# Row maxima over 64 queries of two heads and scores of one head, both in 64x64 TensorE tiles

**Profiler page.** One profiled execution on the slowest core, in us unless ns is written; L12 is line 12 of the kernel. 1 busy time (PEld: TensorE's weight loads), 2 busy tenths in 40 slices (PEclk: granted clock), 3 DMA queues, 4 the chain that ended last, 5 costly groups with the idle time before them and its releaser, 6 DMA issues.

```text
span 269.7 us, 6324 instructions
## 1 busy us (share of the span) xinstructions
PE 248.7 (92%) x2312; PEld 115.3 (43%) x2325; DVE 224.5 (83%) x312; ACT 216.3 (80%) x518; POOL 125.9 (47%) x260
## 2 busy tenths in 40 slices
PE   5675899999999999998999998999999999999996
PEld 5342556533444242334443344346433522444384
DVE  3843899999999999999999999999999889722152
ACT  1699889897998798998887889884758798899821
POOL 8575557497899441073330854624204333424130
PEclk9999999999999999999999999999999999999999
DMA  7627062432124101202125501101110320232114
GB/s 233 202 62 160 17 136 62 100 77 64 22 60 102 38 4 23 60 19 63 22 50 152 154 6 22 40 19 22 22 21 2 79 52 11 58 108 71 23 41 134
DMA packets 49102, 17.62 MB, mean 65 GB/s; under 512 B 43120, under 2 KB 48560, under 8 KB 49072
## 3 DMA queue, kind: packets, MB, share of 16 engines
q1 hardware_dynamic: 48384, 16.43, 25.2%
q10 hardware_dynamic: 688, 0.79, 0.9%
HBM read 4.46 MB, written 2.10 MB: 24 GB/s over the span
## 4 chain that ended last, share of the span: by engine, by line
PE 63%; DVE 17%; ACT 9%; issue 6%; POOL 3%; POOLq 0%; ACTq 0%; DVEq 0%
PE ps L826 19%; PE ps L807 11%; DVE PM L671 10%; PE ps L792 9%; PE ps L766 6%; ACT PR L557 5%; PE ps L866 5%; PE ps L845 5%; PE ps L864 3%; PE ps L784 2%; PE ps L835 2%; PE ps L853 1%; PE ps L756 1%; DVE STAT L633 1%; DVE AO L695 1%
## 5 line engine op out<-in xcount | busy, mean ns | idle before, releaser
L557 ACT ACTIVATE PR<-ps 128x512 f32<-128x512 f32 (+1 forms) x320 | 155.6, 578 | 25.6 <-PE ps L807 24.2
L671 DVE TENSOR_REDUCE PM<-ps 128x8 f32<-128x1024 f32 x144 | 168.6, 1217 | 4.2 <-PE ps L792 3.5
L826 PE MATMUL ps<-PR,VA 128*32 128x512 f32 (+3 forms) x768 | 76.2, 494 | 0.6 <-ACT PR L557 0.4
L807 PE MATMUL ps<-STACKS 64*128 64x512 f16 (+3 forms) x384 | 68.3, 327 | 1.1 <-ACT PR L557 0.4
L465 POOL TENSOR_SCALAR_AFFINE_SELECT PR<-PR 128x512 f32<-128x512 f32 x64 | 39.7, 637 | 58.4 <-ACT PR L557 58.4
L792 PE MATMUL ps<-STACKS 64*128 64x128 f16 (+2 forms) x640 | 58.0, 261 | 1.8 <-DVE PM L671 1.5
L792 PEld LDWEIGHTS ps<-STACKS 64*128 64x128 f16 x640 | 25.8, 94 | 34.8 <-DVE PM L671 20.1
L807 PEld LDWEIGHTS ps<-STACKS 64*128 64x128 f16 x384 | 22.3, 93 | 38.8 <-ACT PR L557 20.8
L480 POOL TENSOR_TENSOR HB<-MIXED,GATE 128x512 bf16<-128x512 f32 x16 | 16.7, 1042 | 34.4 <-DVE MIXED L725 27.1
L826 PEld LDWEIGHTS ps<-PR,VA 128*32 128x32 f32 x768 | 17.9, 108 | 28.3 <-issue 23.8
L766 PE MATMUL ps<-WP,XT 128*128 128x392 f32 x64 | 24.7, 512 | 4.6 <-ACT XT L503 4.1
(11 more groups left out here) (94 smaller groups left out, 249.7 us busy)
## 6 DMA issues: line engine op xcount, KB each, us to landing
X<-x SPq DMA_DIRECT2D x8, 256.0 KB, 6.4
out<-X SPq DMA_DIRECT2D x16, 128.0 KB, 1.8
MIXED<-w SPq DMA_DIRECT2D x3, 512.0 KB, 3.8
STACKS<-MT SPq DMA_DIRECT2D x64, 2.0 KB
WP<-w_proj ACTq DMA_DIRECT2D x1, 392.0 KB, 4.4
WO<-wo ACTq DMA_DIRECT2D x1, 256.0 KB, 6.2
STACKS<-MIXED SPq DMA_TRANSPOSE x16, 3.3
MT<-MPW SPq DMA_TRANSPOSE x16, 2.4
```

The lines of the kernel that those rows point to most:

```text
L557: a.activation(PR[:, k % RING, j, 0:width], bank(step)[:, 0:width], ACT.Exp, scale=scale_bits).then_inc(s_exp, 1)
L671: v_.tensor_reduce(spots, two_banks(step).rearrange("p h (a s n) -> p h a s n", a=2, n=P), AX.X, ALU.max).then_inc(m_max, 1)
L807: mm = t_.matmul(bank(step)[:, at:at + width], KS[rows, grp, (b * QT + kb) * P:(b * QT + kb + 1) * P], QS[rows, grp * PAIRS_OF_HEADS + j / ...
L826: mm = t_.matmul(o_bank(o)[VW * j:VW * (j + 1), CHUNK - width:CHUNK], VA[:, b * KVH + grp, kb, :], PR[:, n % RING, j, at:at + width], star ...
```

**Old kernel.**

| quantity | value |
|---|---|
| time, median of 3 runs (lowest, highest) | 272.4 us (272.1, 272.5) |
| span of the profiled execution | 269.7 us |
| TensorE matmul busy | 248.7 us (92%), 2312 instructions |
| VectorE busy | 224.5 us (83%) |
| ScalarE busy | 216.3 us (80%) |
| GpSimd busy | 125.9 us (47%) |
| share of the chain that ended last | PE 63%, DVE 17%, ACT 9%, issue 6%, POOL 3% |

**Reference program.**

```python
xn = _layernorm(x, axis=-1)                               # x: (2, 1024, 256)
# attention
q = apply_rope((xn @ wq).reshape(b, t, 16, 16).transpose(0, 2, 1, 3), cos, sin)
k = apply_rope((xn @ wk).reshape(b, t, 4, 16).transpose(0, 2, 1, 3), cos, sin)
v = (xn @ wv).reshape(b, t, 4, 16).transpose(0, 2, 1, 3)
k, v = jnp.repeat(k, 4, axis=1), jnp.repeat(v, 4, axis=1)
attn = jnp.einsum('bhqd,bhkd->bhqk', q, k) / np.sqrt(16)
attn = jnp.where(jnp.triu(jnp.ones((t, t), dtype=bool), k=1)[None, None], -jnp.inf, attn)
a = jnp.einsum('bhqk,bhkd->bhqd', jax.nn.softmax(attn, axis=-1), v).transpose(0, 2, 1, 3).reshape(b, t, 256) @ wo
# mixture: bfloat16 weights, two of eight experts for each token, FF = 64
h = jax.nn.silu(ragged_dot(xb, w1b)) * ragged_dot(xb, w3b)
return x + a + scatter_add(ragged_dot(h, w2b) * scores)
```

**Modification.** The row maxima are now made for rows of 64 queries of two heads at a time. One fill holds four 64x64 tiles: two halves of TensorE's rows (a head each, a bank each) times two halves of its columns (another head each, a half of the partitions each). Causal blocks are cut at 64 keys instead of 128. The count of fills stays 5 and 13, but the first of each job's five diagonal fills, one in each of the 16 jobs, has 256 columns of a bank instead of 512. All five diagonal fills of a job are masked, where two were, each mask over 64 or 128 columns of a tile instead of 256; in a job of the second chunk the diagonal fills come last instead of first. A fill takes 4 or 12 matmuls. The maxima lie in 8 rows of 64 queries instead of 4 tiles of 128, so that the DMA which turns them moves an array twice as long, and the four which place them write runs of 64 instead of 512 numbers. GpSimd makes two small masks at the start where it made three with seven selects. The scores of a head are made by two 64x64 matmuls (one for each half of the keys) in place of one of 64x128. The orders and banks are unchanged.

```diff
+HALF = P // 2
+ROWS_OF_CHUNK = 2 * CQ
 SPOTS = 8
-HEAD_SPOTS = QT * SPOTS
-FILLS = [[
-    ([(0, 0, 1), (1, 1, 1), (2, 2, 1), (3, 3, 1)], True, (0, 16, 8)),
-    ([(2, 0, 2), (3, 0, 2)], False, (17, 8, 1)),
-    ([(1, 0, 1), (3, 2, 1)], False, (9, PILE * HEAD_SPOTS, 18)),
-], [
-    ([(4, 4, 1), (5, 5, 1), (6, 6, 1), (7, 7, 1)], True, (32, 16, 8)),
-    ([(4, 0, 4)], False, (36, 2, 1)),
-    ([(5, 0, 4)], False, (44, 2, 1)),
-    ([(6, 0, 4)], False, (52, 2, 1)),
-    ([(6, 4, 2), (7, 4, 2)], False, (49, 8, 1)),
-    ([(7, 0, 4)], False, (60, 2, 1)),
-    ([(5, 4, 1), (7, 6, 1)], False, (41, PILE * HEAD_SPOTS, 18)),
-]]
-
-
-def maxima_of(chunk):
-    steps = []
-    for blocks, diagonal, (first, apart, step) in FILLS[chunk]:
-        each = [[(pair, *block) for block in blocks] for pair in range(PAIRS_OF_HEADS)]
-        if apart == PILE * HEAD_SPOTS:
-            steps.append((sum(each, []), diagonal, (first, apart, step)))
-        else:
-            steps += [(parts, diagonal, (first + PILE * HEAD_SPOTS * pair, apart, step)) for pair, parts in enumerate(each)]
-    return steps
-
-
-MAXIMA = [(o, f, *fill) for o, (_, c, _) in enumerate(JOBS) for f, fill in enumerate(maxima_of(c))]
+LOW, HIGH = CQ, ROWS_OF_CHUNK - CQ
+
+
+def region(row):
+
+    return 2 * row + 1 if row < CQ else 2 * (ROWS_OF_CHUNK - 1 - row)
+
+
+def shared(short, long):
+    return [(short, 0, short + 1), (long, 0, long + 1)], HALF, (region(long) * SPOTS - short - 1, 8)
+
+
+DIAGONALS = [
+    ([(3, 0, 4)], 4 * HALF, (region(3) * SPOTS, 1)),
+    shared(2, 4),
+    shared(1, 5),
+    shared(0, 6),
+    ([(7, 0, 8)], CHUNK, (region(7) * SPOTS, 1)),
+]
+BEFORE = [([(row, -8, 8)], CHUNK, ((region(row) * SPOTS + (3 if row < CQ or row == 7 else 7)), 1)) for row in range(ROWS_OF_CHUNK)]
+FILLS = [DIAGONALS, BEFORE + DIAGONALS]
+MAXIMA = [(o, f, *fill) for o, (_, c, _) in enumerate(JOBS) for f, fill in enumerate(FILLS[c])]
...
-        MX = sb("MX", [P, 2, CQ, PAIRS_OF_HEADS, PILE])
-        MPW = sb("MPW", [P, 2, CQ, P], F16)
-        MP = MPW[:, :, :, 0:2 * GRP].rearrange("p s i (h c a) -> p s i h c a", h=PILE, c=2)
-        MT = sb("MT", [P, 2, CQ, P], F16)
+        MX = sb("MX", [P, 2, PILE, ROWS_OF_CHUNK])
+        MPW = sb("MPW", [P, 2, ROWS_OF_CHUNK, P], F16)
+        MP = MPW[:, :, :, 0:2 * PILE].rearrange("p s j (h c) -> p s h c j", h=PILE)
+        MT = sb("MT", [P, 2, ROWS_OF_CHUNK, P], F16)
...
-        PM = sb("PM", [P, 2, GRP, QT, SPOTS])
-        PM2 = sb("PM2", [P, GRP, CQ, SPOTS // 4])
+        PM = sb("PM", [P, 2, CHUNKS, PILE, ROWS_OF_CHUNK, SPOTS])
...
-                        for part in range(2):
-                            row = h * ROWS + 3 * HD + part
-                            pairs = slice(grp * PAIRS_OF_HEADS, (grp + 1) * PAIRS_OF_HEADS)
+                        for a in range(PAIRS_OF_HEADS):
+                            row = h * ROWS + 3 * HD
                             tokens = slice(b * SEQ + c * CHUNK, b * SEQ + (c + 1) * CHUNK)
-                            sp.dma_start(QS[row:row + 1, pairs, tokens],
-                                         MT[2 * (PILE * h + part):2 * (PILE * h + part) + 2, n % 2].rearrange("a i n -> a (i n)")).then_inc(m_rows[n % 2], 16)
+                            sp.dma_start(QS[row:row + 2, grp * PAIRS_OF_HEADS + a, tokens].rearrange("r (j q) -> r j q", q=HALF),
+                                         MT[2 * h:2 * h + 2, n % 2, :, a * HALF:(a + 1) * HALF]).then_inc(m_rows[n % 2], 16)
...
-                    row = PM[:, grp % 2, 0]
-                    spots = bass.AP(row.tensor, row.offset + first, [row.ap[0], [HEAD_SPOTS, PILE], [apart, 2], [step_, 2]])
-                    v_.tensor_reduce(spots, two_banks(step).rearrange("p h (a s n) -> p h a s n", a=2, n=P), AX.X, ALU.max
+                    maxima = PM[:, grp % 2, c].rearrange("p h r s -> p h (r s)")[:, :, first:first + spots]
+                    v_.tensor_reduce(maxima, two_banks(step)[:, :, 0:spots * wide_].rearrange("p h (s n) -> p h s n", n=wide_), AX.X, ALU.max
                                      ).then_inc(m_max, 1)
...
-                    v_.tensor_reduce(MX[:, n % 2].rearrange("p i a (h o) -> p (a h) i o", o=1), PM[:, grp % 2, :, tiles, 0:(c + 1) * CQ],
-                                     AX.X, ALU.max).then_inc(m_row, 1)
+                    v_.tensor_reduce(MX[:, n % 2], PM[:, grp % 2, c], AX.X, ALU.max).then_inc(m_row, 1)
...
-                    tiles = b * QT + max(part[1] for part in parts) + 1
+                    tiles = b * QT + c * CQ + max(part[0] for part in parts) // 2 + 1
                     after(pe, stacked[0], 16 * ((tiles + 1) // 2))
                     after(pe, stacked[1], 16 * (tiles // 2))
                     for h in range(PILE):
                         bank_free(step, h)
-                    if diagonal:
+                    quarters = [(h, a, slice(ROWS * h, ROWS * (h + 1)), slice(HALF * a, HALF * (a + 1)))
+                                for h in range(PILE) for a in range(PAIRS_OF_HEADS)]
+                    ends_at = [sum(part[2] for part in parts[:k + 1]) for k in range(len(parts))]
+                    masked_ = parts[0][1] == 0
+                    if masked_:
                         if n == 0:
                             pe.wait_ge(halved, 16)
-                        for half in range(2):
-                            for h in range(PILE):
-                                rows = slice(ROWS * h, ROWS * (h + 1))
-                                keys = bank(step, h).rearrange("p (s a k) -> p s a k", s=CQ, a=2)[:, :, half, :]
-                                t_.matmul(keys, SHOW_TO[half][rows], HIDE[rows].unsqueeze(1).broadcast_to([ROWS, CQ, ROWS]),
-                                          start=half == 0, stop=False, skip_group_check=True)
-                    at = 0
-                    for pair, i, kb, n_kb in parts:
-                        for h in range(PILE):
-                            rows = slice(ROWS * h, ROWS * (h + 1))
-                            lhs = QS[rows, grp * PAIRS_OF_HEADS + pair, (b * QT + i) * P:(b * QT + i + 1) * P]
-                            rhs = KS[rows, grp, (b * QT + kb) * P:(b * QT + kb + n_kb) * P]
-                            mm = t_.matmul(bank(step, h)[:, at * P:(at + n_kb) * P], lhs, rhs, start=not diagonal and at == 0,
-                                           stop=at + n_kb == CQ, skip_group_check=True)
-                        at += n_kb
+                        for h, a, rows, half in quarters:
+                            bank_ = bank(step, h)[half].rearrange("p (s k) -> p s k", k=HALF)
+                            hidden_ = bank_[:, ends_at[0] - 1:ends_at[-1]:max(ends_at[-1] - ends_at[0], 1)]
+                            t_.matmul(hidden_, SHOW[rows], HIDE[rows].unsqueeze(1).broadcast_to([ROWS, len(parts), ROWS]),
+                                      start=True, stop=False, skip_group_check=True)
+                    for (row, first, count), end in zip(parts, ends_at):
+                        tokens = b * SEQ + c * CHUNK + row * HALF
+                        keys = b * SEQ + c * CHUNK + first * HALF
+                        for h, a, rows, half in quarters:
+                            mm = t_.matmul(bank(step, h)[half, (end - count) * HALF:end * HALF],
+                                           QS[rows, grp * PAIRS_OF_HEADS + a, tokens:tokens + HALF],
+                                           KS[rows, grp, keys:keys + count * HALF],
+                                           start=not masked_ and end == count, stop=end == ends_at[-1], skip_group_check=True)
                     mm.then_inc(m_ps, 1)
                 elif kind == "scores":
                     k, j = divmod(n, GRP)
...
                     bank_free(step)
                     for kb, at, width in SLOTS[c][i]:
                         last = b * SEQ + (c + 1) * CHUNK
-                        mm = t_.matmul(bank(step)[:, at:at + width], KS[rows, grp, (b * QT + kb) * P:(b * QT + kb + 1) * P],
-                                       QS[rows, grp * PAIRS_OF_HEADS + j // PILE, last - width:last], start=True, stop=True)
+                        for half in range(2):
+                            keys = (b * QT + kb) * P + half * HALF
+                            mm = t_.matmul(bank(step)[half * HALF:(half + 1) * HALF, at:at + width], KS[rows, grp, keys:keys + HALF],
+                                           QS[rows, grp * PAIRS_OF_HEADS + j // PILE, last - width:last], start=True, stop=True)
                     mm.then_inc(s_ps, 1)
```

More of the change, by code:

```diff
@@ L204, in build @@
         IDF = sb("IDF", [P, P])
-        MASKS = sb("MASKS", [P, ROWS + 2 * P], BF16)
-        HIDE = MASKS[:, 0:ROWS]
-        SHOW_TO = [MASKS[:, ROWS + a * P:ROWS + (a + 1) * P] for a in range(2)]
+        MASKS = sb("MASKS", [P, 2 * ROWS], BF16)
+        HIDE, SHOW = MASKS[:, 0:ROWS], MASKS[:, ROWS:2 * ROWS]
         ONE = sb("ONE", [1, P])
@@ L320, in _ @@
                              ).then_inc(x_in[n], 16)
```

(27 more changed lines are left out.)

**Outcome.** Run time went up by 1.0%.

The changed kernel takes 275.3 us (median; 274.2 to 275.4), the kernel before 272.25 us on the same chip: a ratio of 1.0103, with a 95% interval of 1.0076 to 1.0130. It is slower by about 3 us; 266.5 us was forecast. The span of its profiled execution is 273.5 us.

A forecast was written before the change was run, and what follows sets the result against it. VectorE was taken to bound 40 to about 220 us: 8.6 us saved on reductions, about half a microsecond given back, 8 us net, three quarters (6 us) reaching the end, from 272.25 to 266.5 us; range 262.0 to 272.0 us.

The forecast's parts named there:

- the longer turning and placing: Way of the row maxima through the DMAs: longer by perhaps a microsecond, mostly hidden behind the next job.
- sets the pace: From 40 to about 220 us VectorE was taken as the bound, busy 19.85 of 20 us in the first window.
- 6 us of its saving: Part of the 8 us less VectorE work expected to reach the end of the kernel.
- the saving: VectorE: 16 reductions over 512 instead of 1024 elements, about 0.54 us each, 8.6 us; 8 us after a longer first-chunk reduction.
- three quarters of it: Share of 8 us VectorE saving let through, since TensorE and ScalarE are close behind in fixed orders: 6 us.
- the quarters themselves: TensorE: four 64x64 tiles should stream in the time of the pair before, so it neither gains nor loses much.
- the rival: TensorE column halves do not overlap: fills and score pairs stream twice, 60 us there, about 290 us; chance of slower 0.14.

**Why the prediction was wrong.**

The time was forecast to fall to 266.5 us and rose to 275.3 us. The main cause of the slowdown is the longer way of the row maxima through the DMAs. The changed kernel, at 275.3 us, fell to 272.2 us when only the turn of the maxima was cut from eight 128x128 blocks to one, with every matmul, mask and reduction left as changed. A longer turn alone, put into the kernel before, raised 272.0 to 273.4 us.

- The step that failed first: the longer turning and placing was put at "perhaps a microsecond, mostly hidden behind the next job". The size was right: the turn lands 3.2 us after its issue in the median where it took 2.4 us, the four placing DMAs are issued over 2.02 instead of 1.81 us, and the last one lands 1.71 instead of 1.58 us after its issue. It is not hidden. TensorE takes its steps in order, and when a job's first score stands at its head and the maxima have not landed, everything behind it waits. That cost time in 5 of the 16 jobs, with 0.5 to 1.0 us each and 3.5 us in sum.
- The step that failed next, and by more: VectorE "sets the pace" from 40 to 220 us, read from its 19.85 busy us of 20, so that 6 us of its saving would reach the end. With 112 of the 144 reductions of the kernel before halved, VectorE's work fell from 224.5 to 171.9 us and the time by only 1.2 us, from 272.0 to 270.8 us. So VectorE was full without being the bound: its work just about filled the time that the rest of the kernel took anyway. The Trainium skill, Perfetto Trace Analysis, section Identifying Performance Opportunities, takes the engine with the highest occupancy for the most contended one, to be worked on first; for VectorE here the measurement says otherwise.
- So most of the saving could not reach the end, though three quarters of it were counted on. Its size was right (16 reductions at 684 instead of 1217 ns, about 8.5 us), but halving 16 reductions alone in the kernel before was worth 1.4 us (272.0 to 270.5 us), not 6.
- TensorE was rightly taken to lose nothing in the quarters themselves: four 64x64 matmuls of 512 columns take 0.39 to 0.41 us together, where one alone shows 0.39 us, and the rival, that the two column halves do not overlap, did not come about. But a part of the change that keeps TensorE from losing was not seen: with the scores back in 64x128 tiles the kernel takes 283.2 us, and the changes of tile shape between fills and scores in its trace pause TensorE's weight loads for about 0.2 us each.
- The sum that the runs show: the VectorE saving gives 1.4 us, and the longer turn takes 3.1 us, which makes +1.7 us of the measured 3.1 us. Against the forecast the saving is 4.6 us short (6 to 1.4), and the turn adds 3.1 us. The other 1.4 us of the slowdown no run accounts for. The trace of the changed kernel with the short turn still shows, against the kernel before, 0.4 us of waiting for the maxima at one job, a first score that comes 0.5 us later behind ScalarE's exponential with its maxima long landed, and a wait ahead of the last output (0.9 us there, 0.5 us in the changed kernel, none before). What moved these was not tried, and neither were the longer list of masks and the larger count of matmuls by themselves.

**What to carry to other kernels.**

An engine that is busy for 99% of a stretch need not be its bound: a kernel that leaves much of its work out says in one run how much time there is to win (here 1.2 us for 52.6 us of VectorE's work). A new layout of a small intermediate is to be priced by its serial way, from the engine that makes it over each DMA to the in-order engine that waits for it, and above all by how little slack the jobs have there. Operations that alternate on TensorE are best kept in one tile shape: here fills and scores in two shapes took 283.2 us, in one shape 275.3 us.

**What the runs showed of the hardware.**

- Turning 128 rows of 2-byte numbers with a DMA took hardly longer for four blocks than for one: one 128x128 block landed in 2.3 us, four in 2.4 us, eight in 3.1 to 3.2 us (medians).
- Changing between 64x64 and 64x128 tiles came with 0.16 to 0.23 us of paused weight loads a time; the kernel that changes at every turn between fills and scores took 7.8 us more than the one in 64x64 tiles alone.
- Four 64x64 tiles ran truly together. The timeline of the changed kernel has four matmuls of 512 columns in the time of one, and the Trainium skill, TensorEngine Tiling (Array Packing), section Tiling Modes, says that different tiles load and multiply in parallel, which these rows bear out:

```profile
87.17 0.39 PE L797 MATMUL ps<-STACKS 64*64 64x512 f16 x4
87.38 0.39 PE L779 MATMUL ps<-STACKS 64*64 64x512 f16 x4
```

- A clearing of 0.9 us, put on GpSimd ahead of the first power of the layer norm, moved the whole kernel: TensorE was 1.75 us late by 20 us, and with the same clearing on the idle VectorE 0.2 us. By 32 us both traces are a further 0.8 to 0.9 us late. In each of them TensorE's clock was granted at 1.2 instead of 2.4 GHz for 3.4 us of that stretch, from 28.4 and from 26.5 us on.
